# Loads of x issued by ScalarE on its own DMA queue, early in the next tile

### What is the reference?

```python
def reference(inputs, W):                 # inputs [2048, 32, 64], W [496, 64, 64]
    idx_i, idx_j = np.triu_indices(32, k=1)
    vi = inputs[:, idx_i, :]
    vj = inputs[:, idx_j, :]
    vidots = jnp.einsum('bpd,pde->bpe', vi, W)
    return vidots * vj                    # [2048, 496, 64]
```

### Which lines change?

The load is taken off SyncE. ScalarE issues it on its own DMA queue, ahead of its copy of product fill 2 (the third) of the next tile, after waiting for VectorE's last fill and GpSimd's last fill of the tile whose buffer is loaded. SyncE's and ScalarE's loops are cut differently, to the same work.

```diff
+X_LOAD_AT = ("products", 2)
@@ sync
-            def load_x(body, half):
-
-                buf = (half + 1) % X_BUFS
-                sp.dma_start(x_sb[:, buf, D:], x[body * 2 + (half + 3), :, :]).then_inc(x_loaded[buf], 16)
-
             stores(FIRST, 0, -1)
-            load_x(0, -1)
-            with sp.Fori(0, BODIES - 1) as body:
+            with sp.Fori(0, BODIES) as body:
                 for half in range(2):
                     stores(STEADY, body, half)
-                    load_x(body, half)
-            stores(STEADY, BODIES - 1, 0)
-            load_x(BODIES - 1, 0)
-            stores(STEADY, BODIES - 1, 1)
             stores(LAST, BODIES, 0)
@@ scalar
-            def drains(order, body, half):
+            def load_x(order, body, half):
+
+                buf = (half + 1) % X_BUFS
+                by_vector = order.index(("products", max(set(range(FILLS)) - set(TO_SCALAR))))
+                vector_count = freed_before(order, body, half, by_vector) + 1
+                gpsimd_count = upto(body, half, len(TO_SCALAR), len(TO_SCALAR))
+                act.compute_val(vector_count)
+                act.compute_val(gpsimd_count)
+                act.wait_ge(freed[by_vector % SLOTS], vector_count)
+                act.wait_ge(multiplied, gpsimd_count)
+                act.dma_start(x_sb[:, buf, D:], x[body * 2 + (half + 3), :, :]).then_inc(x_loaded[buf], 16)
+
+            def drains(order, body, half, before=None):
                 waited = set()
                 for n, (kind, which) in enumerate(order):
+                    if before is not None and (kind, which) == X_LOAD_AT:
+                        load_x(*before)
                     if kind != "products":
...
             drains(FIRST, 0, -1)
-            with act.Fori(0, BODIES) as body:
-                for half in range(2):
-                    drains(STEADY, body, half)
+            drains(STEADY, 0, 0, before=(FIRST, 0, -1))
+            drains(STEADY, 0, 1, before=(STEADY, 0, 0))
+            with act.Fori(1, BODIES) as body:
+                drains(STEADY, body, 0, before=(STEADY, body - 1, 1))
+                drains(STEADY, body, 1, before=(STEADY, body, 0))
             drains(LAST, BODIES, 0)
```

### What did one profiled run look like?

One profiled execution on the slowest core, in us unless ns is written; L12 is line 12 of the kernel. 1 busy time (PEld: TensorE's weight loads), 2 busy tenths in 40 slices (PEclk: granted clock), 3 DMA queues, 4 the chain that ended last, 5 costly groups with the idle time before them and its releaser, 6 DMA issues.

```text
span 696.2 us, 11062 instructions
## 1 busy us (share of the span) xinstructions
PE 550.3 (79%) x3904; PEld 365.6 (53%) x3904; DVE 477.9 (69%) x816; ACT 181.8 (26%) x192; POOL 274.1 (39%) x183
## 2 busy tenths in 40 slices
PE   5696986959869597786969869698796978869880
PEld 3473754627456374654727556374554736546440
DVE  2487775957758587675866768577675876759771
ACT  3241322314123141321413223141221413223110
POOL 1354442444425353342543424443342543424540
PEclk9899897989989899898998989999898998989995
DMA  8999999999999999999999999999999999999996
GB/s 344 428 430 424 431 429 411 410 381 435 406 397 423 385 430 395 435 425 397 404 389 431 426 400 430 396 430 403 411 422 389 425 404 428 430 402 401 425 432 291
DMA packets 22046, 285.14 MB, mean 410 GB/s; under 512 B 2448, under 2 KB 2448, under 8 KB 2960
## 3 DMA queue, kind: packets, MB, share of 16 engines
q1 hardware_dynamic: 22032, 284.96, 98.9%
HBM read 24.90 MB, written 260.05 MB: 409 GB/s over the span
## 4 chain that ended last, share of the span: by engine, by line
issue 52%; POOL 34%; PE 5%; DMA 4%; DVE 2%; POOLq 0%; ACT 0%; DVEq 0%; ACTq 0%; SPq 0%
POOL ring L350 34%; PE psum L218 4%; DMA y<-ring 4%; DVE ring L325 2%; DMA x_sb<-x 1%; PE psum L203 1%; POOLq L347 0%; ACT L293 0%; ACT ring L301 0%; ACT x_t L293 0%; DVEq L98 0%; POOLq L356 0%; DVEq L281 0%; DVEq L272 0%; ACTq L281 0%
## 5 line engine op out<-in xcount | busy, mean ns | idle before, releaser
L325 DVE TENSOR_TENSOR ring<-psum,x_sb 128x256 f32<-128x256 f32 (+15 forms) x816 | 477.9, 652 | 204.2 <-PE psum L218 133.5
L218 PE MATMUL psum<-w_sb,x_t 64*128 64x512 f32 (+7 forms) x2880 | 524.6, 498 | 45.0 <-DVE ring L325 39.6
L350 POOL TENSOR_TENSOR ring<-ring,x_sb 128x1024 f32<-128x1024 f32 (+5 forms) x176 | 273.3, 1568 | 401.9 <-ACT ring L301 401.9
L218 PEld LDWEIGHTS psum<-w_sb,x_t 64*128 64x128 f32 x2880 | 319.1, 198 | 199.3 <-DVE ring L325 124.3
L301 ACT COPY ring<-psum 128x1024 f32<-128x1024 f32 x112 | 113.5, 1013 | 365.6 <-PE psum L218 318.6
L203 PE MATMUL psum<-ident,x_sb 64*128 64x64 f32 x1024 | 55.1, 245 | 82.4 <-DMA x_sb<-x 76.1
L203 PEld LDWEIGHTS psum<-ident,x_sb 64*128 64x128 f32 x1024 | 56.8, 158 | 112.7 <-issue 106.2
L293 ACT COPY x_t<-psum 128x768 f32<-128x768 f32 (+1 forms) x79 | 67.2, 851 | 119.7 <-PE psum L203 117.8
L293 ACT ACT_TABLE_LOAD x1 | 1.3, 1283 | 6.8 <-PE psum L203 6.8
L340 POOL TENSOR_SCALAR_AFFINE_SELECT ident<-ident 128x128 f32<-128x128 f32 x1 | 0.3, 294 | 0.1
L337 POOL MEMSET ident<- 128x128 f32 x1 | 0.2, 205 | 0.3 <-POOLq L372 0.3
## 6 DMA issues: line engine op xcount, KB each, us to landing
y<-ring SPq DMA_DIRECT2D x128, 1984.0 KB, 13.2
x_sb<-x SPq DMA_DIRECT2D x15, 1024.0 KB, 16.1
w_sb<-w SPq DMA_DIRECT2D x4, 1024.0 KB, 12.5
w_sb<-w SPq DMA_DIRECT2D x2, 1280.0 KB, 20.5
w_sb<-w SPq DMA_DIRECT2D x1, 768.0 KB, 7.7
x_sb<-x SPq DMA_DIRECT2D x1, 544.0 KB, 4.6
w_sb<-w SPq DMA_DIRECT2D x1, 512.0 KB, 5.6
x_sb<-x SPq DMA_DIRECT2D x1, 480.0 KB, 6.3
```

The costliest lines, as they stand in the source:

```text
L218: product = nc.tensor.matmul(in_psum(slot, lo, hi), x_t[rows, tile_parity, LEFT[lo] + 1 - h, :], w_sb[rows, col:col + (hi - lo) * D], star ...
L325: last = nc.vector.tensor_tensor(in_ring(lo, hi), in_psum(n % SLOTS, lo, hi), right_factors((half + 1) % X_BUFS, lo, hi), ALU.mult)
L350: last = nc.gpsimd.tensor_tensor(in_ring(lo, hi), in_ring(lo, hi), right_factors((half + 1) % X_BUFS, lo, hi), ALU.mult)
```

### How long did it take before?

| | before |
|---|---|
| median of three runs | 697.48 us |
| profiled execution | 697.98 us |
| its span in the trace | 696.2 us |
| busy: PE, DVE, POOL, ACT | 79%, 69%, 39%, 26% |
| moved by DMA | 285.14 MB, 410 GB/s over the span |
| chain that ended last | issue 52%, POOL 34%, PE 5%, DMA 4% |

### What was predicted before the run?

The prediction took the DMA engines as the bound. Only filling 40% of the 24.5 us lost during 14 loads counted, the other terms nothing: 697.5 - 9.8 = 687.7, said as 688 us, range 673 to 702.

### Did it help?

Run time stayed within half a per cent, down by 0.48%.

The kernel after takes 694.1 us (median of six runs, 693.79 to 695.02) beside 697.47 us for the kernel before on the same chip: ratio 0.9952, 95% interval 0.9939 to 0.9964. It is faster, by 3.4 us or 0.5%. The profiled execution has a span of 692.2 us.

The account below looks back on a forecast made before the run.

Parts of the forecast that it names:

- The DMA engines bound the kernel: Where the change acts, DMA engines are busy in nearly every slice of the run; only their rate moves, 283 to 435 GB/s.
- TensorE's wait of 76.1 us: TensorE waiting 15 times for the load of x; nearly all would go, worth about nothing, being off the path setting the end.
- The dip in the rate during a load: While x loads, 283 instead of 435 GB/s for 5 us; laid to bare load latency, which second-queue stores can partly fill.
- 1.75 us for each of 14 loads: Time lost to the lower DMA rate during loads of x, 24.5 us in all; filling 40% would save 9.8 us.
- The way to the other side: Engines lose at each change between store and load packets: 0.9 us for each of 14 loads, 710 us; chance of slower 0.22.
- The third way: The lower DMA rate during a load costs the same wherever the load stands; time stays 697.5 us; chance of the same 0.26.

### Why the prediction missed

The prediction was 688 us, in a range of 673 to 702 us, with a chance of 0.52 for faster. The time is 694.1 us: the direction and the range held it, the size did not, 3.4 us for the 9.8 us forecast.

**The DMA engines bound the kernel.** Right, but it is one of the 16 that does, as said below. With TensorE's wait for x nearly gone, the time fell by 0.5% only, and with the load put as late as possible, so that the DMA share fell to 0.89, the kernel took 734.4 us.

**TensorE's wait of 76.1 us goes and is worth about nothing.** Right, for both kernels as timed. It fell to 5.5 us, and VectorE's and ScalarE's waits for stores rose from 114.0 to 230.4 us. The time of a tile, of 16 in the run, is taken from the landing of one tile's last store to that of the next. With the load issued 5 us later on its own queue TensorE waited 71.4 us and several tiles still took the 41.8 to 41.9 us of the kernel after. The load was foreseen to land in 7 to 10 us; it took 11.0.

**The dip in the rate during a load is the load's latency bare in an ordered queue, and stores from a second queue fill it.** The filling is shown. A packet of x took 414 ns in the mean in the kernel before, where 9 to 14 store packets started during a settled load, and 310 ns in the kernel after, where about 112 did. With the load later on its own queue 97 to 109 store packets went with 309 to 313 ns and 33 to 60 with 337 to 421 ns. Why unmixed packets of x stretch was only argued: the load of the second tile, at the start of the run behind loads of weights and hardly mixed with stores, had packets of 315 ns in the kernel before and 323 in the kernel after. An earlier issue is not what filled the dip: with the load on its own queue but issued 0.5 us behind the tile's eighth store, as in the kernel before, the kernel took 694.15 us.

The Trainium skill (DMA: Bandwidth & Descriptors, Queues, rings and completion order) states that an engine takes turns between its queues packet by packet. The trace agrees, for packets of one row each: about 112 store packets start among the 128 of a load of x. The same page (Rules for kernel authors) states that spreading DMAs over issuing engines does not help bandwidth and only saves issue time. Here 428 GB/s were moved and not 412 between 140 and 180 us, before the other fifteen engines were held up; the measurement decides, for a load among stores.

**1.75 us for each of 14 loads, 24.5 us in all, 40% of it to be had.** This is the step that failed: the term was mis-sized, mainly because 283 GB/s is an average over 16 engines, and the end goes by the last of them. It was too large as an average as well: 104 ns less for each of 8 packets of x on an engine is 0.83 us a load and 11.7 us in all, an estimate from the packet times, and all of it was filled and not 40%.

One DMA engine is slower than the others. Each of the 16 leaves a completion mark when its part of a DMA has landed. In the kernel after the median engine needed 40.3 to 40.6 us for a tile while it ran free, and the slow one 41.84. Its mark comes 6.5 us behind the others, tile after tile. Linked packet to packet back from that mark, in the two tiles where only one chain fits, it has no gap, and its store packets took 617.6 ns in the mean, where the median of all is 592: in them it is never idle, and its packets alone make up the time of the tile.

In the kernel before an engine lagged by 3 to 5 us from tile 3 on. It reached its packets of x when the others were nearly done with theirs, and they did not stretch: in the 7 of 14 loads in which they can be told apart they took 310 to 312 ns, where all packets of the same loads took 394 to 429 ns in the mean. It had little to win. The store with the load behind it cost the slowest engine 7.3 us in most of tiles 6 to 14, which is about a store's 4.95 and 8 packets of 0.309 us. In tiles 1 to 5, with the lag still small, it cost 7.7 to 9.0 us. **So the main cause of the outcome is this: the second queue removed the stretching of the packets of x on all 16 engines, but only the slowest one's counts, and it suffered from it mainly in the first tiles.** By the last marks, tiles 1 to 5 took 212.4 us before and 209.3 us after, 3.1 us less; tiles 6 to 13 took 335.8 and 334.7 us, 1.1 us less. At the two ends the kernel after loses 2.6 us in tile 0 and gains 2.5 us in the last two, since its loads fall one tile earlier. What the other fifteen are ahead in a tile, 1.2 us and more, they now spend waiting for stores, which the full ring of output chunks holds back.

That the slowest engine sets the pace was tested by giving the others room. With the ring in eight chunks of half the size they ran ahead until one engine lagged by 11.4 us; the slowest one kept 42.2 us for every tile and the kernel took 701.1 us. Attempts to spare that engine failed: loads cut into 120 and 8 rows, or 80, 35 and 13, gave it more packets (701.1 and 710.2 us). That its relief makes the kernel faster was thus not shown.

Which engine it is can be read in part. On one chip it was one of the eight that moved the 8-row load. On another it was one of the seven that moved the 35-row load, and in a tile in which its packets can be linked it moved 11 rows of x. The Trainium skill (DMA: Bandwidth & Descriptors, Why a DMA increments its semaphore by 16 and not by 1) states that a DMA which does not use all 16 engines runs on the lowest-numbered ones. By that it is one of engines 0 to 7 on the first chip and one of 0 to 6 on the second. The same page (Latency and other measured facts) names engines 7 and 15 as usually slower. On the second chip the slow one is neither, by the same numbering; the measurement decides.

**The way to the other side: alternating packets cost the engines something.** Not seen on x: 310 ns is the shortest that its packets take. Store packets went from 600 to 603 ns in the mean.

**The third way, the dip costs the same wherever the load stands: 697.5 us.** Excluded as a mechanism by 310 against 414 ns, but the time came out nearer to it than to 688, for the reason above. That 694.1 us lies inside the range is no merit of the sum.

### What carries over to other kernels?

When DMA is the bound, look at the last of the 16 completion marks, not at the mean rate: a dip in GB/s is worth what it costs the slowest engine. Estimate a gain from the stretch of the run in which that engine already lags, which here was all but the first few of sixteen tiles. A load on a second queue is best issued while stores are still queued on every engine, so that the two alternate; issued 5 us later it kept about a quarter of the gain (696.7 us), and issued 8 to 10 us behind the issue of the tile's last store it left the engines without stores to move (734.4 us).

### What did the runs show of the hardware?

One of the 16 DMA engines was slower by 3 to 4% per tile (41.84 us against 40.3 to 40.6) and by 4% per store packet (617.6 ns against 592), and one engine lagged at the end of a tile in every kernel, on three chips at least: by 2.4 to 11.8 us in the later tiles, and by 0.8 to 1.1 us only where the loads came last and all engines ran dry. In a single queue, 8 packets of x for each engine behind stores took 414 ns each in the mean (and 494 ns with the load in two pieces), alternating with stores 310 ns; yet those of a load at the start of the run, behind other loads, took 315 to 323 ns. What makes the difference is open.

Cutting a 1 MB load into three pieces for all 16 engines cost 6.9 us over 14 loads (6.3 us by the ratios to the kernel before), into two pieces 1.0 us. ScalarE needed 0.34 us to issue the load, SyncE 1.08 us.
